# The FFN of every chunk runs one attention group later, and two final projections stand ahead of the last second layer

## The diff under test

In group u the kernel now runs the FFN of chunk u - 1; group 0 has only the transposes of chunk 0, at slot 42. The split of w1 moves from the last group of a batch to the first group of the next batch, and that of w2 to the second group (slots 13 to 19; 2 to 13 for the first expert). The last group also runs H0 to H3 of chunk 31. Behind it come W0, W1, S0 and S1 of chunk 31, W2, W3. The loads of `disp`, `eb2` and the weights, and the waits on the adds, follow.

```diff
@@ -272,13 +272,15 @@
         def parts_of(u):
-            b, g = u // NG, u % NG
-            first = ["P"] if u == 0 else []
-            wo = WO_AT[g] if b else []
-            nxt = ["T"] if u + 1 < U else []
-            return first + ["H0", "H1", "H2", "H3"] + wo + ["S0"] + nxt + ["S1"]
-
-        USES = [(u, k) for u in range(U) for k in parts_of(u)] + [(U, f"W{r}") for r in range(4)]
+            if u == 0:
+                return [(0, "T")]
+            wo = [(u, k) for k in WO_AT[u % NG]] if u // NG else []
+            f = u - 1
+            mine = [(f, f"H{r}") for r in range(4)] + wo + [(f, "S0"), (u, "T"), (f, "S1")]
+            return mine + ([(u, f"H{r}") for r in range(4)] if u == U - 1 else [])
+
+        LAST = [(U, "W0"), (U, "W1"), (U - 1, "S0"), (U - 1, "S1"), (U, "W2"), (U, "W3")]
+        USES = [key for u in range(U) for key in parts_of(u)] + LAST
         USE = {uk: n for n, uk in enumerate(USES)}
         def by_act(k):
@@ -294,7 +296,7 @@
             return USE[(u, k)] + 1
         def chunk_use(u):
-            return USE[(u - 1, "T")] if u else USE[(0, "P")]
+            return USE[(u, "T")]
         ringF = banks[6:8]
         bS1 = banks[0:2]
@@ -336,13 +338,15 @@
         M_AT = {"M1": 1, "M0": 25}
-        FFN0 = 35
+        CHUNK0 = 42
         def plan(u):
             g = u % NG
             parts = parts_of(u)
-            total = sum(WORK[k[0]] for k in parts)
+            total = sum(WORK[k[0]] for _, k in parts)
+            if u == 0:
+                return parts, [WORK["T"] if slot == CHUNK0 else 0 for slot in range(NS * HG)]
             own, others = [], []
             for slot in range(NS * HG):
                 n2, n1, av = widths(slot)
...
@@ -351,13 +355,9 @@
                 own.append((n2 + n1 + 4 * av) / 256)
                 vec = 0.5 + 2.9 * n1 / 256 + (4.5 if ATT0 <= slot < ATT0 + 4 or (u and ATT1 <= slot < ATT1 + 4) else 0)
                 others.append(max(vec, 0.8 + 2.2 * n2 / 256))
-            first = FFN0 if u == 0 else 0
-            if u == 0:
-                total -= WORK["P"]
             level = 0.0
             while True:
-                fill = [max(0, round(max(o, level) - w)) if slot >= first else 0
-                        for slot, (o, w) in enumerate(zip(others, own))]
+                fill = [max(0, round(max(o, level) - w)) for o, w in zip(others, own)]
                 if sum(fill) >= total:
                     break
                 level += 0.02
@@ -366,23 +366,21 @@
                 cut = min(extra, fill[slot], 1)
                 fill[slot] -= cut
                 extra -= cut
-            if u == 0:
-                fill[FFN0 - 2] += WORK["P"]
             return parts, fill
...
@@ -418,6 +416,10 @@
         LAST_ROWS = (3, 7, 11, 15)
         W1_HIGH = (12, 13, 14, 16)
         W1_LOW = (18, 20, 22, 24)
+
+        def w2_slots(b):
+
+            return ((13, 14, 15, 16), (14, 16, 18, 19)) if b else ((2, 4, 6, 8), (3, 5, 9, 13))
@@ -570,28 +572,25 @@
                         sp.wait_ge(scat[i], 16 + 128 * (NB // PB))
                     load_disp(0, 0)
                 if 0 < u < U - 1:
-                    s, v = f_end(chunk_use(u))
+                    s, v = f_end(chunk_use(u - 1))
                     sp.wait_ge(s, v)
                 if u + 1 < U:
                     load_disp(u + 1, (u + 1) % 2)
-                if g == 0:
-                    if u:
-                        s, v = f_end(USE[(u - 1, "S1")])
+                if g == 1:
+                    if b:
+                        s, v = f_end(USE[(u - 2, "S1")])
                         sp.wait_ge(s, v)
                     sp.dma_start(eb2b[:, :], eb2[b, :].rearrange("(a n) -> a n", a=1).to_broadcast([P, C])
                                  ).then_inc(eb2_ld, 16)
-                    if u == 0:
-                        sp.wait_ge(w1_split, 4)
-                        load_w2(0)
-                if g == 1 and b + 1 < B:
+                if g == 2 and b + 1 < B:
                     sp.wait_ge(w2_split, 4 * (b + 1))
                     load_w1(b + 1)
                 pack(u, 0)
                 if u + 1 < U:
                     store_max(u + 1, 0, (u + 1) % NG)
-                if g == NG - 1 and b + 1 < B:
-                    sp.wait_ge(w1_split, 4 * (b + 2))
-                    load_w2(b + 1)
+                if g == 0:
+                    sp.wait_ge(w1_split, 4 * (b + 1))
+                    load_w2(b)
             pack(U - 1, 1)
             sp.wait_ge(added, add_done(len(ADDS) - 1))
@@ -726,7 +725,8 @@
                     nc.gpsimd.tensor_tensor(hl[:, 2 * r:2 * r + 2, :], hf[r % 2][:, :, :],
                                             hh[:, 2 * r:2 * r + 2, :].bitcast(F32), ALU.subtract).then_inc(h_split, 1)
                 if k[0] == "S":
-                    pool.wait_ge(added, add_done(ADD[(u, k)] - 1))
+                    same = ADD[(u, k)] - (1 if (u, k) == (U - 1, "S1") else 0)
+                    pool.wait_ge(added, add_done(same - 1))
                     r = int(k[1])
                     pool.wait_ge(eo_ready, 2 * u + r + 1)
                     settled()
@@ -741,7 +741,7 @@
                     settled()
                     if u == U:
-                        add_wo(B - 1, r, add_done(ADD[(U - 1, "S1")]))
+                        add_wo(B - 1, r, add_done(ADD[(U - 2, "S1") if r < 2 else (U - 1, "S1")]))
                     else:
                         add_wo(u // NG - 1, r, add_done(ADD[(u, k)] - 1))
@@ -771,31 +771,34 @@
                         scatter(NB - 1, i // 2, range(2 * (i % 2), 2 * (i % 2) + 2))
                     if u == 0 and slot in W1_LOW:
                         low_w(0, W1_LOW.index(slot), w1_hi, w1_split, w1h, w1l)
-                    for k in after(u, slot, "W", 1):
-                        part(u, k)
-                    for k in after(u, slot, "H", 2):
-                        part(u, k)
-                    for k in after(u, slot, "S", 2):
-                        part(u, k)
-                    w2_at = (38, 39, 40, 41) if u == 0 else (5, 9, 13, 17)
-                    if g == 0 and slot in w2_at:
-                        low_w(b, w2_at.index(slot), w2_hi, w2_split, w2h, w2l)
-                    w = slot - SCHEDULE[u][1]["H3"] - 4
-                    if g == NG - 1 and b + 1 < B and 0 <= w < 8 and w % 2 == 0:
-                        low_w(b + 1, w // 2, w1_hi, w1_split, w1h, w1l)
+                    for key in after(u, slot, "W", 1):
+                        part(*key)
+                    for key in after(u, slot, "H", 2):
+                        part(*key)
+                    for key in after(u, slot, "S", 2):
+                        part(*key)
+                    if g == 1 and slot in w2_slots(b)[1]:
+                        low_w(b, w2_slots(b)[1].index(slot), w2_hi, w2_split, w2h, w2l)
+                    if g == 0 and b:
+                        w = slot - SCHEDULE[u][1][(u - 1, "H3")] - 4
+                        if 0 <= w < 8 and w % 2 == 0:
+                            low_w(b, w // 2, w1_hi, w1_split, w1h, w1l)
                     if g == 0 and b and slot == 27:
                         low_att(b - 1, 1, 1)
                     if g and slot == 35:
                         low_att(b, (g - 1) // 2, 1 - g % 2)
...
-            for r in range(4):
-                if r == 2:
-                    low_att(B - 1, 1, 1)
-                part(U, f"W{r}")
+                for key in unended(u, "H", 2):
+                    part(*key)
+                for key in unended(u, "S", 2):
+                    part(*key)
+
+            part(U, "W0")
+            part(U, "W1")
+            low_att(B - 1, 1, 1)
+            part(U - 1, "S0")
+            part(U - 1, "S1")
+            part(U, "W2")
+            part(U, "W3")
             pool.wait_ge(added, add_done(len(ADDS) - 1))
...
-                    w = slot - SCHEDULE[u][1]["H3"] - 3
-                    if g == NG - 1 and b + 1 < B and 0 <= w < 4:
+                    for key in after(u, slot, "THW", 1):
+                        part(*key)
+                    for key in after(u, slot, "H", 2):
+                        high_h(*key)
+
+                    if g == 0 and b:
+                        w = slot - SCHEDULE[u][1][(u - 1, "H3")] - 3
                         if w == 0:
-                            act.wait_ge(f_ready, f_full(u, "H3"))
-                        high_w(b + 1, w, w1_ld, w1_hi, w1h)
+                            act.wait_ge(f_ready, f_full(u - 1, "H3"))
+                        if 0 <= w < 4:
+                            high_w(b, w, w1_ld, w1_hi, w1h)
                     if u == 0 and slot in W1_HIGH:
                         high_w(0, W1_HIGH.index(slot), w1_ld, w1_hi, w1h)
-                    w2_at = 36 if u == 0 else 4
-                    if g == 0 and 0 <= slot - w2_at < 4:
-                        if u == 0 and slot == w2_at:
+                    if g == 1 and slot in w2_slots(b)[0]:
```

(66 more changed lines are left out.)

## The computation

```python
x = L0_attn_x                                   # (8, 1024, 256)
xn = layernorm(x)
x = x + attn(xn, w_qkv, w_o) + ffn(xn, ...)
# attn: 16 heads of 16, causal, scores / sqrt(256), softmax, @ v, @ w_o
# ffn: logits = relu(xn @ rw1 + rb1) @ rw2 + rb2; top 2 of 8 experts, softmax of the two
disp = zeros((8, 1024, 256)).at[ids_f, pos_c].add(xr * keep)       # rows of each expert
h = relu(einsum("enc,ech->enh", disp, ew1) + eb1[:, None, :])      # first layer, H = 1024
eo = einsum("enh,ehc->enc", h, ew2) + eb2[:, None, :]              # second layer
y = eo[ids_f, pos_c] * (probs_f * keep)[:, None]                   # summed over the 2 choices
```

## Where the time went without the edit

| | kernel before |
|---|---|
| time, median of 3 | 1803.38 us |
| profiled execution, its own time | 1805.22 us |
| its span | 1803.5 us |
| mean granted TensorE clock | 0.984 |
| TensorE matmul busy | 1720.1 us (95%) |
| VectorE busy | 1383.7 us (77%) |
| ScalarE busy | 1157.9 us (64%) |
| GpSimd busy | 825.0 us (46%) |

### Its profile

How to read it: one execution, slowest core, us unless ns; L and a number is a source line. 1 busy time by engine, 2 the same in 40 slices (tenths; PEclk the granted TensorE clock), 3 DMA queues, 4 the chain that set the end, 5 groups by cost and what they waited for, 6 DMA issues and landing times.

```text
span 1803.5 us, 35679 instructions
## 1 busy us (share of the span) xinstructions
PE 1720.1 (95%) x12065; PEld 1100.4 (61%) x12065; DVE 1383.7 (77%) x4047; ACT 1157.9 (64%) x2425; POOL 825.0 (46%) x822
## 2 busy tenths in 40 slices
PE   6995999998899999999999999999999999999996
PEld 5874877774455566556555665665565556556654
DVE  6654788766588888888888888888888888888871
ACT  4542545455576777776777677776776677677764
POOL 5652555555433543443444434443533444344443
PEclk9997999998899999999999999999999999999998
DMA  9676555445144555455454545454555445444512
GB/s 323 220 170 200 174 177 167 151 140 142 46 104 68 105 80 103 79 96 95 77 92 75 101 75 101 78 106 77 98 95 96 86 69 101 75 89 78 89 28 36
DMA packets 158598, 196.76 MB, mean 109 GB/s; under 512 B 26619, under 2 KB 133507, under 8 KB 158288
## 3 DMA queue, kind: packets, MB, share of 16 engines
q1 hardware_dynamic: 134192, 172.63, 42.4%
q0 software_dynamic: 24224, 21.85, 8.1%
HBM read 112.80 MB, written 93.91 MB: 115 GB/s over the span
## 4 chain that ended last, share of the span: by engine, by line
PE 82%; DVE 5%; DMA 3%; ACT 3%; issue 3%; SPq 2%; POOL 1%; DVEq 0%; ACTq 0%; POOLq 0%
PE bank L1270 20%; PE bank L1402 15%; PE bank L1423 14%; PE bank L1304 13%; PE bank L1274 6%; PE bank L1275 5%; PE bank L1276 5%; DVE bank L1121 2%; DMA xd<-disp 2%; PE bank L1366 2%; SPq L470 2%; DMA xb<-in_L_attn_x_dram 1%; ACT pt L880 1%; ACT hf L899 1%; PE bank L1283 1%
## 5 line engine op out<-in xcount | busy, mean ns | idle before, releaser
L880 ACT ACTIVATE pt<-bank 128x512 f32<-128x512 f32 (+3 forms) x1536 | 746.0, 493 | 395.1 <-PE bank L1402 367.8
L1121 DVE CUSTOM_DVE_ANT_0 bank<-bank,causal 128x128 f32<-128x128 f32 (+3 forms) x1024 | 502.8, 498 | 180.1 <-PE bank L1304 166.1
L1402 PE MATMUL bank<-qs,ks 98*128 98x512 bf16 (+3 forms) x1536 | 519.3, 338 | 11.2 <-ACT pt L880 6.7
L1304 PE MATMUL bank<-ks,qs 96*128 96x512 bf16 (+3 forms) x1536 | 503.0, 330 | 15.3 <-DVE mxA L1121 6.6
L1124 DVE TENSOR_REDUCE mxB<-bank 128x1 f32<-128x512 f32 x512 | 348.6, 688 | 49.4 <-PE bank L1304 42.6
L1402 PEld LDWEIGHTS bank<-qs,ks 98*128 98x128 bf16 x1536 | 148.6, 97 | 305.8 <-ACT pt L880 217.3
L704 POOL TENSOR_SCALAR_AFFINE_SELECT pt<-pt 128x512 f32<-128x512 f32 x256 | 168.8, 660 | 353.0 <-ACT pt L880 352.7
L1423 PE MATMUL bank<-pt,vh 128*32 128x512 f32 (+3 forms) x3072 | 329.3, 501 | 0.6 <-POOL pt L704 0.6
L726 POOL TENSOR_TENSOR hl<-hf,hh 128x512 fp32r<-128x512 f32 x128 | 163.8, 1279 | 132.3 <-ACT hh L923 132.3
L1304 PEld LDWEIGHTS bank<-ks,qs 96*128 96x128 bf16 x1536 | 150.3, 99 | 50.4 <-DVE mxA L1121 16.9
L1270 PE MATMUL bank<-w2h,hl 128*128 128x256 f32 x512 | 178.4, 348 | 0.0
(11 more groups left out here) (156 smaller groups left out, 3107.5 us busy)
## 6 DMA issues: line engine op xcount, KB each, us to landing
qk_parts<-qst SPq DMA_DIRECT2D x64, 384.0 KB, 2.6
ks<-qk_parts SPq DMA_DIRECT2D x192, 128.0 KB, 4.4
qs<-qk_parts SPq DMA_DIRECT2D x192, 128.0 KB, 7.1
v_ones<-vst SPq DMA_DIRECT2D x64, 256.0 KB
wstage<-in_L_ffn_ew_dram SPq DMA_DIRECT2D x16, 1024.0 KB, 8.5
vh<-v_ones SPq DMA_DIRECT2D x32, 512.0 KB, 3.7
disp<-fill SPq DMA_DIRECT2D x8, 1088.0 KB, 11.9
xd<-disp SPq DMA_DIRECT2D x32, 272.0 KB, 8.6
```

What stands on the lines that cost most here:

```text
L880: nc.scalar.activation(pt[s % 2][:, j, 0:nq], bS2[j % 2][:, 0:nq], ACT.Exp, scale=RS).then_inc(exp_done, 1)
L1121: nc.vector.tensor_tensor_reduce(bank, bank, causal[:, 512 - nk:512], 1.0, LOWEST, ALU.add, ALU.max, accum_out=dst).then_inc(s1_max, 1)
L1304: o = mm(bank[:, 0:nk], qs[g][0:KR, qt // 4, j, P * (qt % 4):P * (qt % 4 + 1)], ks[g][0:KR, kc, j, 0:nk], start=True, stop=True)
L1402: o = mm(bank[:, 0:nq], ks[g][0:KR + MROWS, kt // 4, j, P * (kt % 4):P * (kt % 4 + 1)], qs[g][0:KR + MROWS, c, j, q0 - 512 * c:512], start ...
```

## Measured

The edit hardly moved the run time (+0.35%).

The changed kernel took 1810.02 us (median, 1806.01 to 1812.8) against 1803.12 us of the kernel before (1798.97 to 1807.39) in the same comparison: a ratio of 1.0035, 95% interval 1.0025 to 1.0044. It is slower by about 7 us; the profiled executions differ by 4.6 us (spans 1808.1 and 1803.5 us).

What follows compares the result with a forecast made beforehand. TensorE was taken to set the pace in most groups, so only the two ends change: -15 (group 0) + 7 (last group) + 0.5 (tail) = -7.5 us, about 1795.5 us, range 1788 to 1803.

Steps and rivals of the forecast that it cites:

- The step that failed: Middle groups: TensorE sets the pace in most; they only shift by one chunk with the same passes, so no change.
- well ahead: Group after group 0: the weights w2 are split there, well ahead of their use, at no cost.
- The front: Group 0, last 13 slots: without the FFN they take 11 us instead of 26.3, removing about 15 us.
- The last group: Last group: gains 48 first-layer passes of chunk 31, 5.8 us, and about 0.5 us of transposes; taken as +7 us.
- The tail: Behind attention: 48 second-layer passes cost nothing; last projections' adds wait for two row scatters; taken as +0.5 us.
- at full clock, as forecast: Tail: projections behind the second-layer passes may run at the full clock instead of 5.50 us for 24.
- The rival that I named for a slower end: Last group and tail 14 us longer, low clock leaving group 0 only 9 us gain: 1808 us; chance of slower 0.08.

## Review

### Why the prediction was wrong

I forecast 1795.5 us, faster, out of three terms: 15 us less in group 0, 7 us more in the last group, 0.5 us more behind it; the groups between were to change nothing. The kernel took 1810.02 us, 7 us more than before.

**Main cause.** The split of w2 moved into the second group of a batch at slots 13 to 19, and there the fourth low part stands behind the add of the projection W1 in GpSimd's program. In the trace GpSimd took them in that order, the add at 658.72 us and the part at 659.52, though the part's input was ready at 655.99. S0, the first half of the second layer, planned right behind W2 from slot 22, waits for the part: 1.46 us on average, once in each of seven batches, 10.2 us in the trace. With nothing changed but the split put to slots 4 to 17, these waits were gone and the kernel took 1798.87 us, 11.2 us less and 4.2 us less than before the change: this loss alone turns a gain into the measured loss. That edit moves all four parts; that it is the add which delays the fourth is read from the trace, and no run moved the fourth alone.

**The step that failed** is the sentence that the middle groups are only shifted by one chunk, and its support, that w2 is split in the next group "well ahead" of use. It checked the group, not the slot, and put this at nothing; the runs show 13.6 us in the batches of the profiled execution. The program has what was needed: the low parts are planned up to slot 19, the add of W1 comes up in that same slot, and S0 is the next part behind W2. Before, from the second batch on, the parts stood in slots 5 to 17 of the first group, with no add of a projection ahead of them, and TensorE never waited there.

**The front was right, and larger.** Group 0 without its FFN ended 17.8 us earlier (15 forecast): the first first-layer passes of group 1 start at 475.50 instead of 493.31. The wait for the split of w2 at 475 us and the stretch at a granted clock of 0.67 behind it are both gone. From its slot 20, ahead of the FFN that is gone, to slot 4 of group 1 it is 18.4 to 19.6 us shorter in the profiles of the changed kernel and the three experiments. The forecast counted 100 FFN passes and four transposes in the last 13 slots; they held 96 and four, which its sum does not use.

**The last group was about right.** The 48 first-layer passes of chunk 31 cost 5.2 us there (7 forecast), and the profiles of the changed kernel and the three experiments agree within 0.1 us; at 0.12 us a pass they come to 5.8.

**The tail was mis-sized.** I gave 0.5 us for the final adds that wait for the row scatters; the tail behind the last attention bank grew by 4.6 us. I counted one step of waiting. The trace shows four in a row: W0's add, 4.56 us from issue to landing; W1's, 4.21; the scatters of S0 and S1, 5.7 from the first issue to the last landing; W2's and W3's adds, 6.5. With S0 and S1 ahead of all four projections the kernel took 1806.18 us, 3.8 us less, with the same passes on TensorE; so the order costs this, not the number of passes, and in the trace it is the adds that wait. TensorE did run the last projections at full clock, as forecast, but their adds waited 5.2 us longer for the scatters.

The Trainium skill, DMA: Bandwidth & Descriptors, section "Anatomy of one DMA — SWDGE (gpsimd) path", puts one DMA of GpSimd's at about 2.0 us plus bytes over 436e3; for the 256 KB of W0's add that makes an estimate of 2.6 us. This trace does not agree for the adds into `out`: W0's took 4.56 us and W1's 4.21 us from issue to landing, and the measurement decides.

**The sum as measured**, by the profiled executions: -18.8 us up to group 4 (a difference of +1.7 us between the two executions, ahead of the change, is in it), +13.6 in the batches, +5.2 in the last group, +4.6 in the tail: +4.6 us. With both edits, the split earlier and S0 and S1 first, the kernel took 1795.25 us, which is within 0.3 us of what I had forecast, by a different sum and for another kernel.

**The rival that I named for a slower end** was a last group and tail 14 us longer with a low clock in the emptier group 0, 1808 us. The time came close to it, but not in that way: the last group and the tail took 9.8 us more, group 0 gave 17.8 us and not 9, and its granted clock was 0.50 only up to 450 us, ahead of the FFN that the change takes away, and 0.98 to 1.00 behind that.

**What stays open.** Of the 13.6 us in the batches 10.2 are seen as waits, and 11.5 went with the earlier split. About 1.6 us of the 13.6 came in one batch, at a granted clock of 0.83; the run with S0 and S1 first, with the same split of w2, does not have them. With the earlier split 2.1 us remain, and slots 4 to 20 of the second group, where the split then stands, took 2.1 us longer than in the changed kernel; which instruction costs them is not shown. In the changed kernel's tail the add of W1 was issued only when W0's had landed (3.55 us of idle time), though the program asks W1 for no landing that W0 did not wait for. With the split of w2 earlier it was the same (3.56 us), while with S0 and S1 first the two were issued together; no run tells why.

### What to carry to other kernels

When work is shifted by a stage, check each producer's last piece against its consumer's first use slot by slot, on the engine that makes it, with everything that now stands ahead of it in that engine's order; a wait of 1.5 us in each of seven batches took back 11 of the 18 us gained once, and the sign turned. At the end of a kernel, count the landings that wait for one another: the passes moved into the gap of TensorE were done 1.6 us before the projections that had to wait anyway, but the adds ordered behind them cost 4 to 6 us a step here.

### What the runs showed of the hardware

Up to slot 20 of group 0 TensorE, VectorE, ScalarE and GpSimd run the same instructions in all five kernels, yet slot 20 came between 1.2 us earlier and 2.7 us later than in the kernel before. The granted clock differs there: from 440 to 450 us it was 0.97 in the run with S0 and S1 first, the earliest, 0.89 in the kernel before, and 0.50 in the changed kernel and the two other runs, the latest.

```profile
440.00:450.00 10.00, 9.51 (x40) 2.44 (x37) 5.70 (x17) 4.91 (x13) 7.56 (x10) 0.50 1.05 175
```

```profile
440.00:450.00 10.00, 8.05 (x52) 2.53 (x51) 8.24 (x23) 7.38 (x18) 8.46 (x10) 0.97 0.99 148
```

The first is the changed kernel (40 matmuls in the window), all at the lower level of 1.2 GHz; the second is the run with S0 and S1 first (52), nearly all at 2.4 GHz. In the ten microseconds before, TensorE was busy for 7.16 and 7.12 us, at 0.50 and 0.52, so its busy time there does not tell the two apart; what did is not shown. A single profiled execution therefore carries some 4 us that belong to no edit, and spans are better compared point by point than at the end.
